# Graph-attention logits: source rows added during the gather instead of by identity products

### What is the reference?

```python
def gatv2(x, src, dst, Ws, bs, Wd, bd, attn):
    H, D = attn.shape                       # (8, 96), then (1, 768)
    fs = (x @ Ws + bs).reshape(-1, H, D)
    fd = (x @ Wd + bd).reshape(-1, H, D)
    e = jax.nn.leaky_relu(fs[src] + fd[dst], 0.2)
    logits = jnp.einsum('ehd,hd->eh', e, attn)
    ...
```

### Which lines change?

- The fd rows are spread by TensorE straight from `fd`, which is now stored as float32r; the copies to `fdc` are gone.
- ScalarE copies the spread rows from PSUM to the ring slot (`take`).
- The indirect DMA gathers the fs rows with `compute_op=add` onto the slot; it waits for that copy.
- VectorE reduces from the ring slot; its addition and the identity products are gone.
- In `project`, GpSimd instead of SyncE issues the copies of the two fd parts.

```diff
@@ project
+        @block.gpsimd
+        def _(pool):
+            for b in range(NB):
+                pool.wait_ge(s_parts, b + 1)
                 for h in range(2):
                     own, other = slice(h * NEAR, (h + 1) * NEAR), slice((1 - h) * NEAR, (2 - h) * NEAR)
-                    to = R.fd[:, ds(b * 2 + h, 1), :].squeeze(1)
-                    sp.dma_start(to[own], high_[own].bitcast(F32)).then_inc(s_moved, 16)
-                    sp.dma_start(to[other], low_[own].bitcast(F32)).then_inc(s_moved, 16)
+                    nc.gpsimd.dma_start(R.fd[own, b * 2 + h, :], high_[own]).then_inc(s_moved, 16)
+                    nc.gpsimd.dma_start(R.fd[other, b * 2 + h, :], low_[own]).then_inc(s_moved, 16)
+                pool.wait_ge(s_moved, 64 * (b + 1))
+                pool.sem_inc(s_free, 1)
@@ logits, scalar
+            def take(n, j):
+                act.wait_ge(s_spreaded, n + 1)
+                act.wait_ge(s_part, n + 1)
+                nc.scalar.copy(g[:, j, :].rearrange("p (a e) -> p a e", a=2), psZ[j % 4][:, :, 0:half]).then_inc(s_mm, 1)
-            def rows(n, k):
-                b = act.value_load(R.near_block[0:1, ds(n, 1)], min_val=0, max_val=NEAR_BLOCKS - 1)
-                act.wait_ge(s_mm, n + 5)
-                nc.scalar.copy(fdc[k][:], blk(R.fd, b)).then_inc(s_rows, 1)
             spreads(0, 0, 0)
             with act.Fori(0, PAIRS) as i:
                 for s in range(2):
...
+                    spreads(i * 2 + s + 1, 1 - s, i + s)
+                    for k in range(4):
+                        take(i * 8 + s * 4 + k, s * 4 + k)
@@ logits, gpsimd
             for n in range(NEAR_VISITS):
-                if n >= RING:
-                    pool.wait_ge(s_part, n - RING + 1 + 4)
+                pool.wait_ge(s_mm, n + 9)
                 nc.gpsimd.indirect_dma_start(
                     out=g[:, n % RING, :], out_offset=None, in_=fs,
-                    in_offset=bass.IndirectOffsetOnAxis(ap=R.near_src[:, n:n + 1], axis=0)).then_inc(s_g[n % RING], 16)
+                    in_offset=bass.IndirectOffsetOnAxis(ap=R.near_src[:, n:n + 1], axis=0), compute_op=ALU.add).then_inc(s_g[n % RING], 16)
@@ logits, vector
-                own = psZ[k][:, 1, by_pe - half:half]
-                nc.vector.tensor_tensor(own, own, g[:, j, by_pe:width], ALU.add).then_inc(s_z, 1)
...
+                dve.wait_ge(s_g[j], i * 16 + 16)
+                dve.wait_ge(s_part, n + RING - 1)
+                for h in range(heads):
+                    cut = slice(h * he, (h + 1) * he)
+                    last = nc.vector.scalar_tensor_tensor(out=zr[:, j % 2, cut], in0=g[:, j, cut], scalar=0.0, in1=at[:, cut],
                                                           op0=ALU.max, op1=ALU.mult, accum_out=R.L[:, h, ds(n, 1)])
@@ logits, tensor
                 for a, (lo, hi) in enumerate(cuts):
-                    nc.tensor.matmul(psZ[k][:, a, 0:half], spread[:, j // 4, k, :], fdc[k][:, lo:hi], start=True, stop=True)
-                pe.wait_ge(s_g[j], i * 16 + 16)
-                for a, (lo, hi) in enumerate(added):
-                    last = nc.tensor.matmul(psZ[k][:, a, 0:hi - lo], R.ident[:], g[:, j, lo:hi], start=False, stop=True, skip_group_check=True)
-                last.then_inc(s_mm, 1)
+                    last = nc.tensor.matmul(psZ[k][:, a, 0:half], spread[:, j // 4, k, :], R.fd[:, ds(b, 1), lo:hi].squeeze(1), start=True, stop=True)
+                last.then_inc(s_spreaded, 1)
```

More of the change, by code:

```diff
@@ L405, in project @@
         s_rows, s_turn, s_turned, s_mm, s_taken, s_out, s_store = (c.sem(x) for x in ("rows", "turn", "turned", "mm", "taken", "out", "store"))
-        s_parts, s_moved = c.sem("parts"), c.sem("moved")
+        s_parts, s_moved, s_free = c.sem("parts"), c.sem("moved"), c.sem("free")
         block = c.enter_context(nc.Block())
@@ L421, in _ @@
                 sp.dma_start(table[ds(b * P, P), :], out[:]).then_inc(s_store, 16)
-                sp.wait_ge(s_parts, b + 1)
+            sp.wait_ge(s_store, 16 * (1 + NB))
+        @block.gpsimd
+        def _(pool):
+            for b in range(NB):
+                pool.wait_ge(s_parts, b + 1)
                 for h in range(2):
                     own, other = slice(h * NEAR, (h + 1) * NEAR), slice((1 - h) * NEAR, (2 - h) * NEAR)
-                    to = R.fd[:, ds(b * 2 + h, 1), :].squeeze(1)
-                    sp.dma_start(to[own], high_[own].bitcast(F32)).then_inc(s_moved, 16)
-                    sp.dma_start(to[other], low_[own].bitcast(F32)).then_inc(s_moved, 16)
-            sp.wait_ge(s_store, 16 * (1 + NB))
-            sp.wait_ge(s_moved, 64 * (1 + NB))
+                    nc.gpsimd.dma_start(R.fd[own, b * 2 + h, :], high_[own]).then_inc(s_moved, 16)
+                    nc.gpsimd.dma_start(R.fd[other, b * 2 + h, :], low_[own]).then_inc(s_moved, 16)
+                pool.wait_ge(s_moved, 64 * (b + 1))
+                pool.sem_inc(s_free, 1)
         @block.scalar
@@ L433, in _ @@
             act.sem_inc(s_store, 16)
-            act.sem_inc(s_moved, 64)
+            act.sem_inc(s_free, 1)
             act.sem_inc(s_turn, 1)
@@ L476, in _ @@
                 dve.wait_ge(s_store, b * 16 + 16)
-                dve.wait_ge(s_moved, b * 64 + 64)
+                dve.wait_ge(s_free, b + 1)
                 high, low = byhead(high_[:]), byhead(low_[:])
@@ L546, in logits @@
     cuts = [(0, half), (half, width)]
-    by_pe = half + (3 * he if heads > 1 else half // 2)
-    added = [(0, half), (half, by_pe)]
     PAIRS, BATCHES = VQ // 2, VQ
@@ L556, in logits @@
         zr = c.sb("zr", [P, 2, width])
-        fdc = [c.sb(f"fdc{k}", [P, width], FR) for k in range(4)]
         psZ = [c.ps(f"psZ{k}", [P, 2, BANK]) for k in range(4)]
@@ L561, in logits @@
         s_d = [c.sem(f"d{s}") for s in range(2)]
-        s_away, s_spread, s_rows, s_mm, s_part = (c.sem(x) for x in ("away", "spread", "rows", "mm", "part"))
+        s_away, s_spread, s_spreaded, s_mm, s_part = (c.sem(x) for x in ("away", "spread", "spreaded", "mm", "part"))
         block = c.enter_context(nc.Block())
@@ L601, in _ @@
                 for s in range(2):
[L602 to L607, removed]
+                    spreads(i * 2 + s + 1, 1 - s, i + s)
+                    for k in range(4):
+                        take(i * 8 + s * 4 + k, s * 4 + k)
             for k in range(4):
-                rows(BATCHES * 4 - 4 + k, k)
+                take(BATCHES * 4 - 4 + k, k)
         @block.gpsimd
@@ L622, in _ @@
             chain = Chain(dve, s_v)
-            dve.sem_inc(s_part, 4)
+            dve.sem_inc(s_part, RING)
             chain(nc.vector.memset(one[:], 1.0))
@@ L631, in _, with reduce @@
             chain(nc.vector.tensor_scalar(ah[:, :, 0:hd], ah[:, :, 0:hd], 0.8, None, ALU.mult))
-            def reduce(n, j):
-                k = j % 4
-                dve.wait_ge(s_mm, n + 9)
-                own = psZ[k][:, 1, by_pe - half:half]
-                nc.vector.tensor_tensor(own, own, g[:, j, by_pe:width], ALU.add).then_inc(s_z, 1)
[L638 to L646, removed]
+            def reduce(n, j, i):
+                dve.wait_ge(s_g[j], i * 16 + 16)
[3 more added lines that the diff above has]
+                    last = nc.vector.scalar_tensor_tensor(out=zr[:, j % 2, cut], in0=g[:, j, cut], scalar=0.0, in1=at[:, cut],
                                                           op0=ALU.max, op1=ALU.mult, accum_out=R.L[:, h, ds(n, 1)])
@@ L651, in _, with visit @@
                 for j in range(8):
-                    reduce(i * 8 + j, j)
+                    reduce(i * 8 + j, j, i)
             for j in range(4):
-                reduce(BATCHES * 4 - 4 + j, j)
-            dve.wait_ge(s_part, NEAR_VISITS + 4)
+                reduce(BATCHES * 4 - 4 + j, j, PAIRS)
+            dve.wait_ge(s_part, NEAR_VISITS + RING)
         @block.tensor
         def _(pe):
-            def visit(n, j, i, t):
+            def visit(n, j, t):
                 k = j % 4
+                b = pe.value_load(R.near_block[0:1, ds(n, 1)], min_val=0, max_val=NEAR_BLOCKS - 1)
                 if k == 0:
                     pe.wait_ge(s_spread, t + 3)
-                pe.wait_ge(s_rows, n + 1)
-                pe.wait_ge(s_part, n + 1)
+                pe.wait_ge(s_mm, n + 5)
                 for a, (lo, hi) in enumerate(cuts):
-                    nc.tensor.matmul(psZ[k][:, a, 0:half], spread[:, j // 4, k, :], fdc[k][:, lo:hi], start=True, stop=True)
-                pe.wait_ge(s_g[j], i * 16 + 16)
-                for a, (lo, hi) in enumerate(added):
-                    last = nc.tensor.matmul(psZ[k][:, a, 0:hi - lo], R.ident[:], g[:, j, lo:hi], start=False, stop=True, skip_group_check=True)
-                last.then_inc(s_mm, 1)
+                    last = nc.tensor.matmul(psZ[k][:, a, 0:half], spread[:, j // 4, k, :], R.fd[:, ds(b, 1), lo:hi].squeeze(1), start=True, stop=True)
+                last.then_inc(s_spreaded, 1)
             with pe.Fori(0, PAIRS) as i:
```

(6 more changed lines are left out.)

### What did one profiled run look like?

The page is one execution under the profiler, slowest core; times in us unless marked ns, Lnnn a source line. Parts: engine busy times, 40 slices in busy tenths (PEclk is TensorE's granted clock), DMA queues, the critical chain, the costliest instruction groups (busy, mean ns, idle before and its releaser), DMA issues. The chain is left out here.

```text
span 4837.9 us, 80262 instructions
## 1 busy us (share of the span) xinstructions
PE 4083.1 (84%) x19821; PEld 2815.1 (58%) x19821; DVE 2729.5 (56%) x10017; ACT 2010.6 (42%) x3466; POOL 1437.2 (30%) x1450
## 2 busy tenths in 40 slices
PE   6899995699939899968883687995889994899996
PEld 4566663355515577745552334555887774688884
DVE  5489999688883599988889630008951113000002
ACT  0067773488830488846663310116950000111110
POOL 0055552477720366747772000000000001000001
PEclk9999997799969999989997897798999995899998
DMA  3288884488832699968883005800000000815153
GB/s 108 77 288 292 290 292 135 146 293 294 294 114 91 208 335 335 334 215 295 292 291 121 26 0 133 206 0 0 0 23 0 23 0 33 335 56 212 61 207 132
DMA packets 225551, 796.99 MB, mean 165 GB/s; under 512 B 35830, under 2 KB 61394, under 8 KB 225486
## 3 DMA queue, kind: packets, MB, share of 16 engines
q0 software_dynamic: 110640, 550.11, 33.4%
q1 hardware_dynamic: 113758, 242.97, 15.6%
q10 hardware_dynamic: 1088, 3.15, 0.3%
HBM read 866.74 MB, written 26.59 MB: 185 GB/s over the span
## 5 line engine op out<-in xcount | busy, mean ns | idle before, releaser
L616 POOL DMA_INDIRECT X<-fs,near_src x664 | 633.2, 954 | 869.5 <-POOLq L96 500.1
L669 PE MATMUL l_psZ<-X,ident 128*128 128x396 f32 (+3 forms) x2656 | 826.2, 433 | 4.7 <-DMA X<-fs,near_src 4.1
L867 POOL DMA_INDIRECT a_g<-fs,pair_src x664 | 704.6, 1061 | 234.8 <-issue 103.9
L943 PE MATMUL a_psO<-a_g,a_sel 128*128 128x396 f32 (+1 forms) x1992 | 703.4, 499 | 11.8 <-DVE a_g L891 11.5
L669 PEld LDWEIGHTS l_psZ<-X,ident 128*128 128x128 f32 x2656 | 494.8, 190 | 201.6 <-DMA X<-fs,near_src 15.0
L922 ACT ACTIVATE a_g<-a_g,L 128x99 f32<-128x99 f32 (+1 forms) x1494 | 529.9, 428 | 148.1 <-DMA a_g<-fs,pair_src 145.1
L597 ACT CAST l_fdc<-fd 128x792 fp32r (+1 forms) x664 | 535.8, 845 | 35.6 <-issue 12.8
L943 PEld LDWEIGHTS a_psO<-a_g,a_sel 128*128 128x128 f32 x1992 | 362.8, 190 | 278.1 <-issue 73.2
L646 DVE SCALAR_TENSOR_TENSOR l_zr<-l_psZ,l_attn 128x99 f32<-128x99 f32 x2656 | 504.2, 256 | 0.0
L666 PE MATMUL l_psZ<-l_fdc,l_spread 128*128 128x396 f32 (+1 forms) x1328 | 422.3, 399 | 43.5 <-ACT l_fdc L597 43.5
L899 DVE TENSOR_TENSOR acc<-acc,a_psO 128x386 f32 (+2 forms) x664 | 343.5, 559 | 97.6 <-PE a_psO L943 93.0
(11 more groups left out here) (353 smaller groups left out, 5601.3 us busy)
## 6 DMA issues: line engine op xcount, KB each, us to landing
r_w<-in_L_ffn_w SPq DMA_DIRECT2D x54, 3456.0 KB
l_dsts<-near_rows SPq DMA_DIRECT2D x166, 256.0 KB, 5.7
m_w<-in_L_ffn_w SPq DMA_DIRECT2D x64, 576.0 KB, 7.2
X<-fs,near_src POOLq DMA_INDIRECT x664, 5.5
a_g<-fs,pair_src POOLq DMA_INDIRECT x664, 4.6
H<-in_L_ffn_b SPq DMA_DIRECT2D x27, 384.0 KB, 3.5
moe_out<-H SPq DMA_DIRECT2D x27, 384.0 KB, 2.3
X<-in_x SPq DMA_DIRECT2D x2, 3456.0 KB, 19.6
```

What stands on the lines that cost most here:

```text
L616: nc.gpsimd.indirect_dma_start(out=g[:, n % RING, :], out_offset=None, in_=fs, in_offset=bass.IndirectOffsetOnAxis(ap=R.near_src[:, n:n + ...
L669: last = nc.tensor.matmul(psZ[k][:, a, 0:hi - lo], R.ident[:], g[:, j, lo:hi], start=False, stop=True, skip_group_check=True)
L867: nc.gpsimd.indirect_dma_start(out=g[:, n % RING, 0:width], out_offset=None, in_=table, in_offset=bass.IndirectOffsetOnAxis(ap=R.pair_src[ ...
L943: last = nc.tensor.matmul(psO[j][:, a, 0:hi - lo], sel[:, j, k, :].bitcast(F32), g[:, j * 2 + k, lo:hi], start=(k == 0), stop=(k == 1))
```

### How fast was the old version?

| what | us |
|---|---|
| median of 3 runs | 4839.11 |
| lowest, highest | 4830.57, 4843.88 |
| the profiled execution | 4839.71 (span 4837.9) |
| TensorE busy | 4083.1 |
| VectorE busy | 2729.5 |
| ScalarE busy | 2010.6 |
| GpSimd busy | 1437.2 |

### Did it help?

Slower: a run takes 8.4% more time than it did.

The changed kernel takes 5241.17 us (median of 8 runs, 5238.78 to 5248.19) against 4836.19 us for the kernel before (8 runs): a ratio of 1.0841, 95% interval 1.0829 to 1.0853, or 405 us more. The forecast of 5480 us had the direction; the loss is about five eighths of the 641 us forecast.

What follows compares the result with a forecast made beforehand. Transfer engines were taken to bound both logits stages: with adding gathers at double packet time, 318 us more in the first and 323 in the second, the projection at zero, 4839 + 641 = 5480 us, range 4750 to 5750.

Steps and rivals of the forecast that it cites:

- What bounded the stages, and what would bound them: Both logits stages: gathers already fill the transfer engines (busy 0.86 and 0.93); adding gathers make VectorE and TensorE wait for them.
- What TensorE and VectorE saved buys nothing: Both logits stages: identity products leave TensorE and the PSUM addition leaves VectorE, without gain, since both then wait for gathers.
- ScalarE stayed within a visit as forecast: Logits stages: ScalarE trades one copy of 845 ns for another from PSUM, so it stays within a visit.
- all 207.2 us of VectorE's addition on the limiting engine: Logits stages: of VectorE's addition into PSUM, which the change removes, 207.2 us were said to be on the limiting engine.
- The doubling of the packet time: Both logits stages: an adding gather also reads its ring row, so packet time doubles; gather shares 0.723 and 0.779 count twice.
- Shares taken as if they filled at 1.00: Both logits stages: doubled gather share plus broadcast share, times the old length, gives the new length: 861 and 781 us.
- The broadcasts' own time: Both logits stages: row broadcasts of q1 keep their shares of the sixteen engines, 0.139 of 543 us and 0.148 of 458.
- The other side: Second read costs no packet time; stages fall some 55 and 30 us, to 4755 us; chance of faster 0.30.
- The projection at zero: Projection: the copies into fd only change their issuer, so their effect was put at zero.

### Why the forecast had the direction right and the size too large

**What bounded the stages, and what would bound them: right.** The forecast said that the gathers already fill the transfer engines, or nearly (DMA share 0.86 and 0.93), and that an adding gather would make them the limit of both logits stages. The main cause of the 405 us is this: in a visit (128 edges, one gather of 128 rows) an adding gather holds the sixteen engines for 2.10 and 2.06 us, where a plain one held them for 1.20 and 1.10 us. With the broadcasts of the destination lists beside them, the engines are then full, and 332 visits take 703 and 690 us where they took 537 and 458, at the pace of TensorE and VectorE. Two runs show it from both sides. The changed kernel with plain gathers in place of adding ones, which overwrite the spread rows and so leave fd out, took 4841.95 us, stages of 492 and 495 us. The kernel before, with nothing changed but that its gathers add, onto old rows, took 5219.81 us, stages of 700 and 686 us. Bytes a second tell the same: 222 and 221 GB/s in both kernels that add whole rows, whatever TensorE and VectorE do beside it.

**"What TensorE and VectorE saved buys nothing": right.** The kernel that adds in transfer and still does all the old products and additions has the same stages within 4 us. Nor does TensorE's granted clock matter here: it was 0.50 of full speed (1.2 GHz) in the changed kernel and 1.00 (2.4 GHz) in that one, and each product that spreads fd rows took 609 ns in the changed kernel, 399 ns in the kernel before; ScalarE, which takes the products over, waited 45.8 us in all for TensorE and 571.1 us for VectorE. ScalarE's new copy took 810 ns where the one that went took 845, so ScalarE stayed within a visit as forecast. One reading behind this step was loose: the forecast put all 207.2 us of VectorE's addition on the limiting engine, but only 87.66 us of it lay in the first stage, where VectorE was full; the rest lay in the second, where TensorE was busy for 449.83 of 458 us and VectorE for 413.41.

**The doubling of the packet time: the term that was too large.** The forecast took an adding gather as exactly twice a plain one, since it must also read what it adds to. Measured on whole rows it was 1.75 times in the first stage and 1.87 in the second, against the kernel before; against the changed kernel with plain gathers (1.13 us in both stages) it was 1.85 and 1.81 times; on half rows, in the first stage, 2.0 times. The Trainium skill, "Collectives: The Full Stack", section "The bandwidth ceiling", puts a reduce-scatter at half the rate of a copying all-gather because its add needs two source reads. The half rows agree (1.48 against 0.74 us a visit); the whole rows, with the engines full, cost less than that, and there the measurement decides. That the second read is what costs was argued, not shown: adding gathers of a whole, a half and a quarter of a row took 2.10, 1.48 and 0.82 us a visit with 144 packets each, so the price is neither one fixed sum for each row nor one for each packet, and it falls less than the bytes do. In us: 785 was forecast for the first stage's gathers and 2.10 x 332 = 697 came; for the second, 714 and 684. That is 118 us of the excess.

**Shares taken as if they filled at 1.00: the other part.** The forecast added the engine time of the gathers and of the broadcasts (lists of destinations sent to all 128 partitions) and took the sum as the stage's length, as if the engines filled at a share of 1.00. The sum was right to be made: with each list sent to one partition alone the changed kernel took 5144.78 us, its stages fell by 50 us each and the gathers' share rose from 99.2% to 108.2%. But the engines fill at 1.08, with these broadcasts and without them. The measured engine time of the first stage, 697 + 0.090 x 703 = 760 us, divided by 1.08 gives 704 us, and for the second 684 + 0.092 x 690 = 747 us gives 692. This is the measured share told in us: it sizes the step and is no second proof of it. That is another 111 us. The broadcasts' own time, forecast at 143 us for both stages, was 127. The three together, 118, 111 and 16 us, make up the 244 us between the 641 forecast and the 397 found in the stages, to within a few us.

**The other side, "faster if adding costs no packet time": its mechanism half true.** With plain gathers in the changed kernel the first stage did fall to VectorE's eight reductions, by 44 us (55 had been put on it). But the second stage rose by 37 us where 30 us less had been put, as GpSimd took 1.19 us to issue a gather, with 0.30 us between two, where the kernel before took 0.96 us. So the new arrangement gained nothing in all (4841.95 us) even where the transfer cost no more. The forecast had not priced GpSimd. Adding makes its issue 1.55 us in the first stage, for half and quarter rows alike (1.57 us for whole rows), and 1.65 to 1.77 us in the second: with adding gathers of a quarter of a row, the transfer engines only 0.56 busy, the kernel still took 5113.2 us, stages of 616 and 647 us, which is GpSimd's issue and gap. So GpSimd would have made the change slower by itself, had the engines not been full.

**The projection at zero: right within a few us.** VectorE waited 102.5 us for the copies of fd before and 107.6 us after, when GpSimd issued them.

### What carries over to other kernels?

Before moving an addition into a transfer, read the DMA share of the stage: at 0.86 to 0.93 there was no room for a transfer that holds the engines 1.75 to 2 times as long, and what it took off TensorE and VectorE bought nothing. Price the issuing engine too: an adding gather of 128 rows cost GpSimd 1.55 us to issue in place of 0.95 us, and with a gap of 0.30 us that is a floor of 1.85 us a visit here. One argument, `compute_op`, put alone into the old kernel priced the whole rewrite: 5219.81 us against 5241.17 us.

### What did the hardware show that was not expected?

- The sum of the queues' shares stops at 1.08, not at 1.00, in all three kernels here that fill the engines: the changed one, the same with the destination lists sent to one partition, and the kernel before with adding gathers.
- An adding gather of 128 rows is 144 packets, for whole, half and quarter rows, and a plain one 80 (whole rows) or 64 (half rows).
- GpSimd takes 0.95 and 0.96 us to issue a plain gather in the two stages of the kernel before, but 1.19 us (1.12 us with half rows) in the second stage of the changed form with plain gathers, where VectorE reads rows of 772 from the ring in place of PSUM. In the first stage of that form, where it reads pieces of 99 from the ring, it stays at 0.96 us (0.97 us with half rows). With half rows the engines were only 0.65 busy, so full transfer engines don't explain it; the cause was not isolated.
